# A causal two-layer convolution kernel: x added by an accumulating transfer, sums and hi parts between ScalarE and VectorE

**Profiler page.** How to read it: one execution, slowest core, us unless ns; L and a number is a source line. 1 busy time by engine, 2 the same in 40 slices (tenths; PEclk the granted TensorE clock), 3 DMA queues, 4 the chain that set the end, 5 groups by cost and what they waited for, 6 DMA issues and landing times.

```text
span 435.8 us, 6046 instructions; the slowest of 8 cores (432.3 to 435.8 us)
## 1 busy us (share of the span) xinstructions
PE 405.1 (93%) x2332; PEld 258.4 (59%) x2332; DVE 225.6 (52%) x459; ACT 196.7 (45%) x240; POOL 55.2 (13%) x178
## 2 busy tenths in 40 slices
PE   4999799999999499995999995999999999999997
PEld 2795547877656155662555642566555677865665
DVE  2178496757766979889466525654342321111110
ACT  2342653596826548986249621634322221111123
POOL 1220321111000051232420000100000000000001
PEclk9977989999999799995999998999999999999999
DMA  7999999998729945152994000399999992223232
GB/s 182 325 301 333 317 326 327 330 336 294 251 70 240 175 122 147 48 151 60 205 242 153 0 2 0 132 202 199 264 192 189 201 290 98 108 111 126 92 122 96
DMA packets 15804, 80.15 MB, mean 184 GB/s; under 512 B 1952, under 2 KB 4384, under 8 KB 15008
## 3 DMA queue, kind: packets, MB, share of 16 engines
q1 hardware_dynamic: 15776, 79.77, 65.3%
HBM read 61.94 MB, written 34.59 MB: 221 GB/s over the span
## 4 chain that ended last, share of the span: by engine, by line
PE 79%; DMA 8%; DVE 7%; ACT 2%; issue 2%; SPq 1%; POOL 0%; POOLq 0%; DVEq 0%; ACTq 0%
PE psum L1013 73%; DMA big<-xs 5%; PE psum L1158 3%; DMA store<-xl 3%; PE psum L1075 2%; DVE store L923 2%; PE psum L1130 1%; DVE store L934 1%; ACT store L635 1%; DVE big L903 1%; DVE store L903 1%; ACT big L666 0%; SPq L487 0%; ACT store L686 0%; ACT junk L656 0%
## 5 line engine op out<-in xcount | busy, mean ns | idle before, releaser
L1013 PE MATMUL psum<-store,wparts 128*128 128x384 f16 (+36 forms) x1512 | 215.6, 302 | 0.9 <-DVE big L923 0.7
L1013 PEld LDWEIGHTS psum<-store,wparts 128*128 128x128 f16 x1512 | 136.1, 97 | 77.7 <-issue 1.3
L1013 PE MATMUL psum<-store,bands 128*128 128x384 f32 (+23 forms) x384 | 117.9, 456 | 8.7 <-DMA bands<-wb 4.4
L1013 PEld LDWEIGHTS psum<-store,bands 128*128 128x128 f32 x384 | 71.9, 200 | 42.1 <-issue 19.2
L763 DVE BATCH_NORM_STATS2 bn<-store 128x6 f32<-128x512 f32 (+4 forms) x88 | 43.9, 564 | 23.5 <-POOL store L556 23.3
L710 ACT ACTIVATE big<-psum,sc 128x512 f32<-128x512 f32 (+13 forms) x21 | 17.4, 828 | 76.6 <-PE psum L1013 75.9
L1013 PE MATMUL psum<-big,wparts 128*128 128x504 f16 (+5 forms) x162 | 39.0, 393 | 11.5 <-DVE store L903 6.2
L983 DVE TENSOR_SCALAR big<-psum,sc 128x896 f32<-128x896 f32 (+11 forms) x16 | 15.4, 960 | 61.3 <-PE psum L1013 61.3
L635 ACT ACTIVATE store<-store,sc 128x128 f32<-128x128 f32 (+15 forms) x32 | 37.1, 1193 | 11.9 <-DMA store<-xl 8.4
L614 ACT ACTIVATE store<-psum 128x128 f32<-128x128 f32 (+10 forms) x22 | 17.6, 804 | 51.0 <-PE psum L1013 44.7
L763 DVE BATCH_NORM_STATS2 bn<-big 128x6 f32<-128x512 f32 (+1 forms) x48 | 29.5, 679 | 14.6 <-DMA big<-xu 14.6
(11 more groups left out here) (189 smaller groups left out, 274.6 us busy)
## 6 DMA issues: line engine op xcount, KB each, us to landing
big<-xu SPq DMA_DIRECT2D x16, 1023.5 KB, 22.8
out_u<-xu SPq DMA_DIRECT2D x16, 1023.5 KB, 17.4
store<-xl SPq DMA_DIRECT2D x2, 1032.0 KB, 19.4
store<-xl SPq DMA_DIRECT2D x2, 968.0 KB, 22.6
store<-xl SPq DMA_DIRECT2D x2, 904.0 KB, 26.3
out_l<-big SPq DMA_DIRECT2D x2, 896.0 KB, 14.8
store<-xl SPq DMA_DIRECT2D x2, 840.0 KB, 27.8
store<-xl SPq DMA_DIRECT2D x2, 776.0 KB, 27.5
```

The source lines that it names most:

```text
L1013: ins = T.matmul(out[:, t:t + cnt, o:o + width], wt, src[:, :, p0:p0 + width], start=b not in seen, stop=last_of[b] == n)
```

**Timings so far.**

| | us |
|---|---|
| time, median of 3 runs | 438.97 (438.62 to 439.28) |
| the profiled execution's own time | 437.61 |
| its span, slowest core | 435.8 |
| PE busy | 405.1 (93% of the span) |
| DVE busy | 225.6 (52%) |
| ACT busy | 196.7 (45%) |
| POOL busy | 55.2 (13%) |
| q1 DMA queue (hardware) | 79.77 MB |

**Reference program.**

```python
def _gn(v, G=8, eps=1e-5):                 # groups of 2 channels: one core's share
    ...
    return ((g - m) / jnp.sqrt(s + eps)).reshape(v.shape)

def _L0_conv_ref(x, weight):               # _L1_conv_ref is the same
    causal_mask = jnp.tril(jnp.ones((H, W), dtype=bool))
    xm = jnp.where(causal_mask, x, 0)
    y = lax.conv_general_dilated(xm, weight[:, None, :, :], window_strides=(1, 1),
            padding=((5, 0), (5, 5)), feature_group_count=C)      # 6 x 11 taps, per channel
    return jnp.where(causal_mask, y, 0)

x = x + _L0_conv_ref(_gn(x), L0_conv_weight)
x = x + _L1_conv_ref(_gn(x), L1_conv_weight)
```

**Change tried.** The add of xs (f) leaves VectorE. GpSimd, after it has corrected and masked a chunk, issues a transfer that reads xs from DRAM and adds it onto the chunk in SBUF; the ring of buffers for xs is gone, and with it SyncE's loads. The sum of the finished chunk is taken by ScalarE in a pass of its own ahead of the squares (so g has two passes). The hi part of the left chunks (h) moves from ScalarE to VectorE. The eight upper stores that SyncE interleaved with the loads are issued in one go. PLAN0 has a new order: all ten pairs of h and l now stand ahead of x, s and the first o.

```diff
@@ -223,31 +223,17 @@
 assert BANK // tiles_per_bank(STEPS1[AHEAD - 1][1]) - nc_of(STEPS1[AHEAD - 1][1]) >= 4
 
 
-def ring_places(sizes, space):
-
-    at, after, p = [], [], 0
-    for k, n in enumerate(sizes):
-        if p + n > space:
-            p = 0
-        at.append(p)
-        after.append(max([j for j in range(k) if at[j] < p + n and p < at[j] + sizes[j]], default=-1))
-        p += n
-    return at, after
-
-
-XS_SPACE = 2 * BIG_WORDS
-XS_RING, XS_AFTER = ring_places([TPC * nc_of(q) for _, q in FORMS], XS_SPACE)
 
 
 
 
 
 PLAN0 = """
-    whxABlruhsrlyzohvcdilkhYZpplfhpfppgoglifffpphkglggohffilppphkgoglifffhkglggohppilffgogkippokikffgpgp
-    pfpgpoifpppgkfgofifgkgfogifgkofigkoik
+    wABhlruhlrhlhlhlhlhlhlhlhlxsoyoivikcdYppppppzkZpgppppgopippppgkgpgopippppgkgoigkgoioikgkggoigkgoigko
+    igkgoigkoigkggg
     """.replace(" ", "").replace("\n", "")
 
-UPPER_FIRST, UPPER_B = 4, 8
+UPPER_B = 8
 
 
 def order0():
@@ -262,7 +248,7 @@
 ORDER0, _N0 = order0()
 SUMS_DONE, _n = {}, 0
 for _letter, _k in ORDER0:
-    _n += {"i": 1, "g": 1}.get(_letter, 0)
+    _n += {"i": 1, "g": 2}.get(_letter, 0)
     SUMS_DONE[_letter, _k] = _n
 
 
@@ -292,7 +278,6 @@
         ones = sb("ones", [P, P], F32)
         bn = sb("bn", [P, 6 * NBN], F32)
         acc = sb("acc", [P, 2, CPG, NS0 // CPG + NE // CPG], F32)
-        form_sums = sb("form_sums", [P, CPG, NE // CPG], F32)
         mconv = sb("mconv", [P, CPG, MC_COLS], F32)
         deficit = sb("deficit", [P, CPG, MC_COLS], F32)
         acc_up = sb("acc_up", [P, 2, len(UPS_SUMMED)], F32)
@@ -361,12 +346,6 @@
 
         def edge_hi_lo(ch):
             return hi_lo(edge_parts[:, ch, 0:PAD + nc_of(FE)], 1)
-
-        def form_at(k):
-            return 2 * BIG_WORDS + XS_RING[k]
-
-        def form_of(k):
-            return big_all[:, form_at(k):form_at(k) + TPC * nc_of(FORMS[k][1])]
 
         def tiled(v):
             return v.rearrange("p (t w) -> p t w", t=TPC)
@@ -456,9 +435,8 @@
         s_zhi = sem("z_hi_done")
         s_junk = sem("sum_done")
         s_zlo = sem("z_split")
-        s_xs = [sem(f"xs_loaded{k}") for k in range(NE)]
+        s_xs = [sem(f"x_added{k}") for k in range(NE)]
         s_scaled = sem("early_conv_scaled")
-        s_mixed = sem("early_chunk_mixed")
         s_formed = sem("early_chunk_formed")
         s_fpad = sem("early_pads_zeroed")
         s_fhi = sem("early_hi_done")
@@ -505,25 +483,12 @@
                 if n == 5:
                     sp.dma_start(bands[:, 1], w_bands[1]).then_inc(s_bands1, 16)
 
-            def load_xs(k):
-                ch, q = FORMS[k]
-                if XS_AFTER[k] >= 0:
-                    sp.wait_ge(s_mixed, XS_AFTER[k] + 1)
-                else:
-                    sp.wait_ge(s_bn, NBN)
-                sp.dma_start(form_of(k), xs[ch][:, XS_AT[q]:XS_AT[q + 1]]).then_inc(s_xs[k], 16)
-
             def store_upper(n):
                 ch, k = divmod(n, UP_PIECES)
                 sp.dma_start(out_u[ch][k], xu[ch][k]).then_inc(s_upper, 16)
 
-            n_upper = 0
-            for k in range(NE):
-                if XS_AFTER[k] >= 0 and n_upper < UPPER_B:
-                    for _ in range(UPPER_FIRST if n_upper == 0 else k % 2):
-                        store_upper(n_upper)
-                        n_upper += 1
-                load_xs(k)
+            for n_upper in range(1, UPPER_B + 1):
+                store_upper(n_upper - 1)
 
             for s, (ch, q) in enumerate(STEPS1):
                 sp.wait_ge(s_fixed, s + 1)
@@ -579,6 +544,9 @@
                         link(G.tensor_tensor(v, v, fix0[:, ch, 0:2], ALU.add))
                     strip = raw_of(ch, q)[:, :, 0:w]
                     G.tensor_tensor(strip, strip, mask_x1[:, :, 0:w], ALU.mult).then_inc(s_formed, 1)
+                    pool.wait_ge(s_formed, k + 1)
+                    raw = store[ch][:, CHUNK_AT[q]:CHUNK_AT[q] + TPC * nc_of(q)]
+                    G.dma_start(raw, xs[ch][:, XS_AT[q]:XS_AT[q + 1]], accum_op=ALU.add).then_inc(s_xs[k], 16)
 
             pool.wait_ge(s_fix1, 1)
             for s, (ch, q) in enumerate(STEPS1):
@@ -656,15 +624,7 @@
                 return A.activation(o, src, ACT.Square, scale=scale, accum_out=slot(1))
 
             for letter, k in ORDER0:
-                if letter == "h":
-                    ch, q = LATE[k]
-                    act.wait_ge(s_scales, 1)
-                    if q == 0:
-                        act.wait_ge(s_bn, NBN)
-                    else:
-                        act.wait_ge(s_lo, k)
-                    A.activation(parts(ch, q)[0][:, :, PAD:], x_of(ch, q)[:, :, PAD:], ACT.Identity, scale=XS2).then_inc(s_hi, 1)
-                elif letter in "wx":
+                if letter in "wx":
                     ch = "wx".index(letter)
                     act.wait_ge(s_wc, ch + 1)
                     for di in range(2):
@@ -690,8 +650,13 @@
                 elif letter == "g":
                     ch, q = FORMS[k]
                     act.wait_ge(s_kw1, 1)
-                    act.wait_ge(s_mixed, k + 1)
-                    squares(raw_of(ch, q), SZ, sums_slot(ch, NS0 // CPG + k // CPG), TPC).then_inc(s_junk, 1)
+                    act.wait_ge(s_xs[k], 16)
+                    slot = sums_slot(ch, NS0 // CPG + k // CPG)
+                    if n_junk[0]:
+                        act.wait_ge(s_junk, n_junk[0])
+                    A.activation(tiled(junk[:, 0:TPC * nc_of(q)]), raw_of(ch, q), ACT.Identity, scale=SZ, accum_out=slot(0)).then_inc(s_junk, 1)
+                    n_junk[0] += 1
+                    squares(raw_of(ch, q), SZ, slot, TPC).then_inc(s_junk, 1)
                     n_junk[0] += 1
                 elif letter == "r":
                     early_out(NE - STATS_BEFORE + k)
@@ -895,6 +860,13 @@
                     dve.wait_ge(s_edge_hi, ch + 1)
                     hi, lo = edge_hi_lo(ch)
                     V.scalar_tensor_tensor(lo[:, 0, PAD:], edge(ch, FE)[:, PAD:], XS2, hi[:, 0, PAD:], ALU.mult, ALU.subtract).then_inc(s_edge_lo, 1)
+                elif letter == "h":
+                    ch, q = LATE[k]
+                    if q == 0:
+                        dve.wait_ge(s_bn, NBN)
+                    else:
+                        dve.wait_ge(s_lo, k)
+                    V.tensor_scalar(parts(ch, q)[0][:, :, PAD:], x_of(ch, q)[:, :, PAD:], XS2, None, ALU.mult).then_inc(s_hi, 1)
                 elif letter == "l":
                     ch, q = LATE[k]
                     hi, lo = parts(ch, q)
@@ -926,17 +898,8 @@
                     dve.wait_ge(s_raw, k + 1)
                     raw = raw_of(*FORMS[k])
                     V.tensor_scalar(raw, raw, SCALE0, NEG_SHIFT, ALU.mult, ALU.add).then_inc(s_scaled, 1)
-                elif letter == "f":
-                    ch, q = FORMS[k]
-                    dve.wait_ge(s_xs[k], 16)
-                    dve.wait_ge(s_formed, k + 1)
-                    at = k // CPG
-                    V.scalar_tensor_tensor(raw_of(ch, q), raw_of(ch, q), 1.0, tiled(form_of(k)), ALU.mult, ALU.add,
-                                           accum_out=form_sums[:, ch, at:at + 1]).then_inc(s_mixed, 1)
-
-            dve.wait_ge(s_mixed, NE)
-            link(V.tensor_scalar(acc[:, 0, :, NS0 // CPG:], form_sums[:], SZ, None, ALU.mult))
-            dve.wait_ge(s_junk, NS0 + NE)
+
+            dve.wait_ge(s_junk, NS0 + 2 * NE)
             V.tensor_reduce(SUMS1, acc[:].rearrange("p a c n -> p (a c) n"), AX.X, ALU.add).then_inc(s_sums1, 1)
             dve.wait_ge(s_tot1, 1)
             link(V.tensor_copy(TOT1, small_ps("stats1", 4)))
```

**Predicted.** The prediction took the kernel, just after the first statistics, as bound by TensorE as long as VectorE feeds it in time. Later third step 20, slow restart 2 and ScalarE sums 2 made 24 us, giving 463 us, range 456 to 478.

**Outcome.** Change in run time: +4.2%.

The change makes the kernel slower: 457.14 us (457.00 to 457.83) against 438.80 us for the kernel before on the same chip. The ratio is 1.0421, 95% interval 1.0403 to 1.0439, or +18.3 us. The profiled execution's slowest core spans 455.2 us, against 435.8 us before. TensorE is busy as long as before (404.1 against 405.1 us), so the added time is time in which it stands idle.

What follows compares the result with a forecast made beforehand.

Steps and rivals of the forecast that it cites:

- The second step: First layer on TensorE: starts earlier, about 144 us instead of 149.17, ends near 154.5, then TensorE idles 27 us.
- The lo part of step 0: On VectorE, behind ten hi and lo parts: done about 181.5 us instead of 153.6, third step 20 us later.
- TensorE's slow restart after the gap: First layer, after the idle gap: 20 matmuls take 6.45 us instead of 4.21, adding 2 us.
- the sums on ScalarE: Before the second statistics: each sum another pass of about 0.93 us, four chunks behind the last step, 2 us.
- The adds that leave VectorE give nothing back: Adds taken off VectorE were hidden behind TensorE, so removing them gains nothing.
- Late accumulating transfers would make it worse: Late transfers would stop ScalarE in its order and add time; no size given, no row had a price.
- Its strongest way to the other side: Step 0 freed in time, 6.2 us wait before the second step gone: about 433 us; faster had chance 0.03.

Runs made afterwards that it cites:

- the order with the scales hoisted and the pairs one step ahead: Kernel after, plan order only: x, s and first corrections behind the third h/l pair, other seven pairs at least one step before their reader; 452.91 us, ratio 1.0350.

**Why the prediction was right, and where a term missed.**

The prediction was 463 us, in a range of 456 to 478 us, slower with a chance of 0.95; the kernel took 457.14 us against 438.80, so the direction and the range held. The time lies 1.1 us above the range's lower end, since the forecast loss, 24 us, was too high against 18.3.

**The main cause.** A step is the convolution of one chunk after the first statistics, from x split into two float16 parts, hi and lo; its result is split in the same way. TensorE may not start the third step of the first layer before the lo part of the result of the first one, step 0, is done, since the two share PSUM banks. The change puts ten pairs of hi and lo parts of x on VectorE ahead of the scales and of the first correction. In the profile after, step 0's lo part is done at 177.6 us instead of 153.6, and TensorE stands idle for 24.33 us in one piece. That the new order alone is enough was shown in the kernel before: given this order and nothing else of the change, it took 460.07 us, 1.0533 times its own time (1.0516 to 1.0549), with the same wait, 27.8 us long. That the rest of the change need not make the kernel slower was shown the other way round: with the scales ahead of seven of the pairs and the zeros of the pads written by VectorE, and with accumulating transfers, second passes, hi parts and upper stores as in the change, the kernel took 438.84 us, 1.0017 times the kernel before (0.9993 to 1.0040). The rest is not free for all that. Counted from the first matmul behind the first statistics (129.79 us in this kernel's trace, 131.88 us in the one before), the third step started 5.7 us earlier than before the change, but the second layer's held-back matmuls started 0.7 us later. TensorE had lost this lead again in its waits, the longest of them 8.33 us, at the end of a chain of GpSimd's chunks, a transfer and ScalarE's passes.

**Step by step.**

- The second step was forecast to start at 144 us and end near 154.5. It ran from 143.1 to 153.4. Right.
- The lo part of step 0 was forecast at 181.5 us, the third step 20 us later. It was done at 177.6 us and the step began 16.3 us later. This is the term that was mis-sized, by 3.9 us. Its named parts were good: 20.8 us for the ten lo parts (20.8 measured, 1.82 to 2.35 us each), 12 us for the ten hi parts (11.5 measured, 1.02 to 1.28 us each), 7 us for weights and scales (7.2 measured). But the two kinds of parts were taken together as 34 us where they make 32.8, VectorE began at 135.2 us and not at 136, and 136 + 34 + 7 is 177: the last 4.5 us up to 181.5 are named nowhere. What does stand there is the correction and the lo part of step 0, and from 175.10 us they took 2.5 us. In the trace before, the same stretch is 4.6 us long (149.03 to 153.64 us), but a lo part of x of 2.08 us stands in it, which the new order puts elsewhere (timeline before, DVE):

```profile
149.03 0.16 DVE L909 TENSOR_TENSOR psum<-psum,fix_ps 128x4 f32<-128x4 f32 x1
...
151.16 2.08 DVE L903 SCALAR_TENSOR_TENSOR store<-store,sc 128x1792 f16<-128x1792 f32 x1
```

- 2 us were forecast for TensorE's slow restart after the gap. The matmuls after the wait took 31.1 us from the start of the third step to the first edge matmul, against 29.8 us before, so 1.3 us. But by the end of the last step of the layer the delay had shrunk again, from 17.6 to 15.5 us: a 0.7 us wait for banks and six matmuls at a low clock (1.44 us, now 0.82) fell away, with 0.7 us left unexplained. The two cores compared differ by 0.45 us at the first statistics. From the start of the third step to the end of the last one the delay changed by -0.8 us, where +2 was forecast.
- 2 us were forecast for the sums on ScalarE. The wait is 2.5 us in the profile. With the last four sums left out the kernel took 454.42 us, beside 457.08 us on the same chip for one that kept them and wrote xs instead of adding it. Right. Together 16.3 - 0.8 + 2.5 make 18.0 us of the 18.7 by which the second layer's held-back matmuls start later.
- "The adds that leave VectorE give nothing back": right to within a microsecond. No wait of TensorE in the trace before names an add, but the 0.72 us wait that fell away was for a lo part that stood behind an add, and this add had waited 3.92 us for its xs (timeline before, DVE and then PE):

```profile
220.37 1.49 DVE L934 SCALAR_TENSOR_TENSOR store<-store,big 128x1280 f32<-128x1280 f32 x1 [3.92 <-DMA big<-xs]
...
223.62 2.35 DVE L923 SCALAR_TENSOR_TENSOR big<-psum,sc,big 128x2048 f16<-128x2048 f32 x1
...
226.12 20.61 PE L1013 MATMUL psum<-store,wparts 128*128 128x448 f16 x128 [0.72 <-DVE big L923]
```

- "Late accumulating transfers would make it worse": they did not, in this order. ScalarE waited 3.2 us for them in all, and with xs written instead of added the kernel took 457.08 us. The Trainium skill, "DMA: Bandwidth & Descriptors", section "SWDGE vs HWDGE vs iDMA", ties an accumulating transfer to GpSimd; by this the engine could not be chosen, and the trace shows what it costs there: 0.89 us an issue, against 0.58 us for a plain one from the same engine.

**What the prediction did not see.** Its strongest way to the other side was that step 0 might be freed in time all the same, at about 433 us. Three kernels freed it in time, their third step starting at 153.7 to 155.0 us, and took 466.94, 452.91 and 438.84 us: the order is enough to make the kernel slow, but undoing it by itself does not make it fast. With the order of the kernel before, the changed kernel took 460.77 us, 1.0543 times the kernel before, no better than with the new one. The reason that an experiment shows is GpSimd's queue. GpSimd had spent about 0.7 us on an early chunk when nothing disturbed it (a correction of 0.23 us and a mask of 0.43 us in the trace before) and now spends 2.0 us or more, since it also waits for its mask and issues the transfer. The zeros of the left chunks' pads, memsets of 0.13 us on GpSimd (0.44 right behind an issue), are queued behind this. With the order of the kernel before and ScalarE's sums placed later, VectorE stood 8.16 us for one of them, with the next correction and ScalarE's hi part (15.28 us idle) behind it. Standing first in the plan, the ten pairs have their pads before the first chunk reaches GpSimd. So the long wait replaced a different loss of the same size. In the order with the scales hoisted and the pairs one step ahead this was shown: moving the pads to VectorE and nothing else gave 438.84 us (1.0017 times the kernel before) for 452.91 us (1.0350). In the order of the kernel before it is read from the trace only. There a second candidate, ScalarE standing 34.2 us before transfers that had not landed, is not enough: with the sums placed later that wait was gone and the kernel took 460.45 us. Not tried: the order of the kernel before with the pads on VectorE, which would show whether that move alone repairs it.

**To carry to other kernels.**

Work moved to an engine with an in-order queue has to be priced for what stands behind it there, not for its share of busy time: GpSimd was busy 16% of the span in the kernel after, and ten memsets of 0.1 to 0.4 us on it were worth 14 us. When an order of work looks like the culprit, put it alone into the old kernel and take it alone out of the new one; here the first said guilty and the second said that something else was waiting behind it. And name every term of a forecast: 4.5 us without a name, for a stretch that took 2.5, and 34 us for parts that make 32.8 were over half of the 5.7 us by which this one was too high.

**What the runs showed of the hardware.**

An accumulating transfer of xs took GpSimd 0.88 us at least to issue (0.89 at the median), a plain one of the same bytes 0.58 us. With adding, GpSimd also stood seven times, 11.8 us in all, before an issue with nothing that the profile shows to wait for, and without it not once.

In the kernel with the pads on VectorE a correction of 128 x 28 elements on GpSimd took 0.23 us in one place and 2.33 us in another, the latter beside a lo part of VectorE with two SBUF operands:

```profile
163.44 0.23 POOL L534 TENSOR_TENSOR store<-store,fix 128x28 f32<-128x28 f32 x1 [56.15 <-DVE store L894]
...
165.62 2.35 DVE L869 SCALAR_TENSOR_TENSOR big<-store,sc,big 128x2048 f16<-128x2048 f32 x1
165.73 2.33 POOL L534 TENSOR_TENSOR store<-store,fix 128x28 f32<-128x28 f32 x1
```

The Trainium skill, "SBUF — State Buffer", section "SBUF: two separate sides", says that a VectorE instruction with two SBUF inputs and a GpSimd one that reads SBUF hold a shared pair of ports in turn, for the whole instruction. The 2.33 us beside 2.35 us agree, and so does the kernel before, where an addition of 128 x 2 elements on GpSimd took 1.92 us beside a lo part of 1.95 us (155.14 us) and 0.20 us at its next place. So work moved from VectorE to a chain on GpSimd can still wait for VectorE.

In TensorE's idle stretch from 154 to 178 us of the kernel after the granted clock was 0.56 on the mean, near the lower of its two levels (1.2 GHz). From 178 to 189 us, with TensorE busy again, it was 0.88, and from 189 to 213 us 1.00 (2.4 GHz).
